# Reordering GpSimd's work in a fused attention and mixture-of-experts kernel: when h units are split, and when a tile's adds are awaited

## The diff under test

In the attention stage h units 2 and 3 are split before the low part of the queries is made, not after it. In the expert stage the wait for the landing of a tile's adds stands ahead of the issue of the next tile's adds, no longer behind its own issue, and ScalarE awaits the landing before it writes into a result buffer again. Gates and tokens are taken with one copy into a new buffer, and the tokens are turned into integers just ahead of the adds.

```diff
@@ attention, GpSimd
                     g.memset(q_tok[p][:, :, :, C_MH:C_ML + 1].bitcast(F32), 0.0).then_inc(q_tok_ready, 1)
+                split_h(2)
+                split_h(3)
+                if nxt2:
                     pool.wait_ge(q_tok_ready, 4 * (b + 2) + 3)
                     g.tensor_tensor(part(q_tok[p], 2), q_heads[p], part(q_tok[p], 0).bitcast(F32), ALU.subtract).then_inc(q_tok_ready, 1)
 
-                split_h(2)
-                split_h(3)
@@ experts, SyncE
-                row, used, read = sp.snap(row), sp.snap(n - 1), sp.snap(2 * (n - 1))
+                row, used, read = sp.snap(row), sp.snap(n - 1), sp.snap(n - 1)
@@ experts, GpSimd
-            def meta(i, p, w):
-                c = w // P
+            def take_meta(i, p, w):
                 hold(pool, passed, rows_ld[p], 16 * i + 16)
-                g.tensor_copy(gate_of[p][:, 0:c], rows[p][:, 0:c, D]).then_inc(meta_ready, 1)
-                g.tensor_copy(idx[p][:, 0:c], rows[p][:, 0:c, TOKEN]).then_inc(meta_ready, 1)
+                g.tensor_copy(meta[p][:, 0:w // P, :], rows[p][:, 0:w // P, D:D + 2]).then_inc(meta_ready, 1)
 
-            def add(i, p, w, part):
+            def add(i, p, w, landed):
                 n, m = 2 * i + p, w // P // 2
+                hold(pool, passed, meta_ready, n + 1)
+                g.tensor_copy(idx[p][:, 0:2 * m], meta[p][:, 0:2 * m, 1]).then_inc(idx_ready, 1)
+                hold(pool, passed, added, landed)
                 for k in range(2):
                     hold(pool, passed, y_ready, 2 * n + k + 1)
                     if k == 0:
-                        hold(pool, passed, meta_ready, 2 * n + 2)
+                        hold(pool, passed, idx_ready, n + 1)
                     for c in range(m * k, m * k + m):
                         g.indirect_dma_start(out, bass.IndirectOffsetOnAxis(ap=idx[p][:, c:c + 1], axis=0),
                                              y_out[p][:, c, :], None, compute_op=ALU.add).then_inc(added, 16)
-                hold(pool, passed, added, added_by(n + 1, part))
 
             def tile(i, p, part, w_before=T, w3=False, w_after=T):
                 before, after = ((i - 1, 1), (i, 1)) if p == 0 else ((i, 0), (i + 1, 0))
-                add(*before, w_before, part)
+                add(*before, w_before, added_by(2 * i + p - 1, part))
                 if w3:
                     w3_part(*after)
                 if w_after:
-                    meta(*after, w_after)
+                    take_meta(*after, w_after)
...
-            add(LAST, 0, HALF, 1)
+            add(LAST, 0, HALF, added_by(N - 1, 1))
+            pool.wait_ge(added, added_by(N, 1))
@@ experts, ScalarE
-            def put(i, p, w):
+            def put(i, p, w, part=None):
+                landed = added_by(2 * i + p - 1, part)
                 n, m = 2 * i + p, w // P // 2
-                act.wait_ge(meta_ready, 2 * n + 2)
+                act.wait_ge(meta_ready, n + 1)
+                wait_for(act, added, landed)
...
-                                            scale=gate_of[p][:, at:at + 1])
+                                            scale=meta[p][:, at, 0:1])
```

More of the change, by code:

```diff
@@ L1168, in expert_phase @@
         run_table = sb("run_table", [1, ROUTED, 2], I32)
-        idx, gate_of = two("idx", [P, TC], I32), two("gate_of", [P, TC])
+        idx, meta = two("idx", [P, TC], I32), two("meta", [P, TC, 2])
         rows = [rows0, sb("rows1", [P, TC, sh.ROW])]
@@ L1205, in expert_phase @@
         run_ready, sums_zero, entries_ready, table_ready = map(sem, "run_ready sums_zero entries_ready table_ready".split())
+        idx_ready = sem("idx_ready")
         passed, passed_sp, meta_ready, added = sem("passed"), sem("passed_load"), sem("meta_ready"), sem("added")
@@ L1211, in expert_phase, with added_by @@
         block = st.enter_context(nc.Block())
-        def added_by(n, part):
+        def added_by(n, part=None):
+            if isinstance(n, int):
+                part = 0 if n <= SINGLE else 1
             return 16 * (4 * n if part == 0 else 4 * SINGLE + 2 * (n - SINGLE))
@@ L1316, in tile @@
                 if w_after:
-                    meta(*after, w_after)
-            meta(0, 0, T)
-            meta(0, 1, T)
+                    take_meta(*after, w_after)
+            take_meta(0, 0, T)
+            take_meta(0, 1, T)
             tile(0, 1, 0)
@@ L1457, in tile @@
                         if not first:
-                            put(*before, w_before)
+                            put(*before, w_before, 0 if w == T else 1)
                         if not final:
```

## What the kernel has to compute

```python
x = x + xattn(ctx, layernorm(x), b, seq_len)          # keys at or beyond seq_len are masked
xn = layernorm(x)
shared = (silu(xn @ sw1) * (xn @ sw2)) @ sw3
w, idx = top_k(softmax(xn @ rw + rb), 2)              # 8 experts, w normalised to sum 1
gates = sum(w[..., None] * one_hot(idx, 8), axis=-2)
h = silu(einsum('btd,edh->beth', xn, ew1)) * einsum('btd,edh->beth', xn, ew2)
routed = einsum('betd,bte->btd', einsum('beth,ehd->betd', h, ew3), gates)
return x + shared + routed
```

## Baseline

| | before |
|---|---|
| median of 3 runs | 1929.21 us (1927.56 to 1933.32) |
| the profiled execution's own time | 1917.36 us |
| its span | 1915.5 us |
| mean granted clock of TensorE | 0.913 |
| busy PE / DVE / ACT / POOL | 88% / 64% / 51% / 50% of the span |
| PE busy in 700 to 1100 us (attention) | 353.59 of 400 us, clock 0.89 |
| PE busy in 1350 to 1650 us (whole tiles) | 300.00 of 300 us, clock 1.00 |
| PE busy in 1650 to 1800 us (mostly half tiles) | 119.80 of 150 us, clock 0.90 |
| PE busy in 1800 to 1915 us (half tiles, end) | 80.38 of 115 us, clock 0.83 |

### One profiled run, no edit

The page is one execution under the profiler, slowest core; times in us unless marked ns, Lnnn a source line. Parts: engine busy times, 40 slices in busy tenths (PEclk is TensorE's granted clock), DMA queues, the critical chain, the costliest instruction groups (busy, mean ns, idle before and its releaser), DMA issues. The chain is left out here.

```text
span 1915.5 us, 40585 instructions
## 1 busy us (share of the span) xinstructions
PE 1676.3 (88%) x12580; PEld 1400.9 (73%) x12580; DVE 1221.1 (64%) x2911; ACT 980.6 (51%) x1814; POOL 948.9 (50%) x1352
## 2 busy tenths in 40 slices
PE   5988888988889888889888948999999999987776
PEld 3776677776677676677676636888888888877776
DVE  6867767767767757767767745556555655554443
ACT  4745545545545544545445624555555555554443
POOL 5345466465465465555456345443444444354445
PEclk9989989888988888988889968999999999998888
DMA  6213223223223223223223236666666666555553
GB/s 226 79 56 111 79 68 120 77 77 110 77 76 111 76 69 108 88 66 121 72 71 106 95 121 195 153 159 151 133 160 157 143 140 162 144 123 139 141 141 62
DMA packets 164489, 218.56 MB, mean 114 GB/s; under 512 B 12492, under 2 KB 123596, under 8 KB 164428
## 3 DMA queue, kind: packets, MB, share of 16 engines
q1 hardware_dynamic: 136684, 181.20, 29.7%
q0 software_dynamic: 27744, 36.59, 11.3%
HBM read 141.09 MB, written 76.66 MB: 114 GB/s over the span
## 5 line engine op out<-in xcount | busy, mean ns | idle before, releaser
L658 DVE TENSOR_REDUCE negm<-s_ps 128x2 f32<-128x512 f32 x512 | 328.9, 684 | 56.2 <-PE s_ps L909 52.6
L1306 POOL DMA_INDIRECT out_rows<-y_out,idx x150 | 235.9, 1573 | 235.6 <-ACT y_out L1437 191.7
L845 ACT ACTIVATE prob<-st_ps 128x512 f32<-128x512 f32 x512 | 279.9, 602 | 77.7 <-PE st_ps L921 69.1
L857 ACT CAST k_rows<-tp 128x512 fp32r<-128x512 f32 x128 | 75.4, 589 | 302.3 <-PE tp L895 302.3
L1501 DVE TENSOR_TENSOR w_lo<-w_raw,w_hi 128x1024 fp32r<-128x1024 f32 x118 | 159.9, 1364 | 74.0 <-ACT w_hi L1428 74.0
L1364 PE MATMUL gate<-x_hi,w_hi 128*128 128x512 f32 (+1 forms) x360 | 140.4, 390 | 58.4 <-DVE h_full L1509 55.0
L1384 PE MATMUL y<-w_hi,h_hi 128*128 128x256 f32 x600 | 170.3, 284 | 4.6 <-DVE h_lo L1513 4.6
L1384 PE MATMUL y<-w_lo,h_hi 128*128 128x256 f32 x600 | 169.7, 283 | 0.0
L1384 PE MATMUL y<-w_hi,h_lo 128*128 128x256 f32 x600 | 169.5, 283 | 0.0
L909 PE MATMUL s_ps<-k_rows,q_rows 64*128 64x256 f32 x1024 | 147.8, 341 | 22.4 <-DVE negm L658 19.4
L1446 ACT ACTIVATE act_g<-gate 128x512 f32<-128x512 f32 (+1 forms) x180 | 95.1, 528 | 137.8 <-PE up L1364 137.4
(11 more groups left out here) (212 smaller groups left out, 4635.7 us busy)
## 6 DMA issues: line engine op xcount, KB each, us to landing
w_raw<-in_L_ffn_ew SPq DMA_DIRECT2D x129, 512.0 KB, 5.1
slot_rows<-zeros SPq DMA_DIRECT2D x43, 516.0 KB, 9.5
stages<-xn_rows SPq DMA_DIRECT2D x64, 258.0 KB, 5.1
c_in<-in_ctx SPq DMA_DIRECT2D x32, 512.0 KB, 4.9
rows<-slot_rows SPq DMA_DIRECT2D x28, 516.0 KB, 3.7
xn_rows<-xn SPq DMA_DIRECT2D x32, 258.0 KB, 2.7
x_in<-in_x SPq DMA_DIRECT2D x32, 256.0 KB, 4.9
x_res<-in_x SPq DMA_DIRECT2D x32, 256.0 KB, 2.8
```

The costliest lines, as they stand in the source:

```text
L658: v.tensor_reduce(negm[:, j, mine], s_ps[:, a * HALF:(a + 1) * HALF].rearrange("p (h s) -> p h s", h=2), AX.X, ALU.max, negate=True).then_ ...
L845: a.activation(prob[:, s % 4, cols], st_ps[:, cols], ACT.Exp).then_inc(exp_done, 1)
L1306: g.indirect_dma_start(out, bass.IndirectOffsetOnAxis(ap=idx[p][:, c:c + 1], axis=0), y_out[p][:, c, :], None, compute_op=ALU.add).then_in ...
```

## Timing with the edit

Faster: a run takes 9.8% less time than it did.

| | before | after |
|---|---|---|
| median | 1928.38 us (4 runs, 1925.74 to 1933.32) | 1740.23 us (4 runs, 1736.97 to 1744.34) |
| ratio, 95% interval | | 0.9023 (0.8994 to 0.9051) |
| span of the profiled execution | 1915.5 us | 1736.0 us |
| mean granted clock of TensorE | 0.913 | 0.965 |
| start to the last xn store (attention) | 1125.1 us | 970.3 us |

The kernel is faster by 188 us, far more than the 100 forecast. Of the 179.5 us by which the span fell, 154.8 lie in attention and 24.7 in the expert stage.

A forecast was written before the change was run, and what follows sets the result against it. The prediction took GpSimd to hold other engines back by its order, not its load, in both stages. From 1929 us it took 55 for attention and 45 for the half tiles: 1829 us, range 1785 to 1870.

The forecast's parts named there:

- 55 us for attention: Attention stage: of TensorE's 69 us waiting for the low parts of h, 55 us were to be gained.
- 45 us for the half tiles: Expert stage, 15 half tiles: earlier weight loads were to gain 45 us, between nothing for the clock and all TensorE's wait.
- TensorE's clock in attention was put at nothing: Attention stage: the 55 us counted waits alone; shorter pauses keeping the clock up were named only for the range's lower end.
- the low side: Whole kernel: the range's lower end, 1785 us, reached if shorter pauses also keep TensorE's clock up.
- these waits would go: Attention's feed-forward down projection: nearly all of TensorE's 69.0 us of waits, 2.5 us in each of 28 batches, would go.
- the query subtraction, now behind the splits, would not be late: Attention, GpSimd: unit 3 is split about 1.2 us after 884.8, before VectorE's query casts end, so the subtraction isn't late.
- 14 of 69: Attention: the part of the 69 us of waits not counted as gain, as some comes back as other waits.
- Nothing to be had in the whole tiles: Expert stage, whole tiles: no gain, as TensorE does not wait there.
- the wait for the landing of the adds held the weight loads: Half tiles: GpSimd's 91.0 us wait delays w3 and meta data, which gate loads; moved, loads start some 7 us earlier.
- VectorE's and ScalarE's own chain: Half tiles: work said to remain, beside TensorE's low clock after idling, once the load starts earlier; no size given.
- The way to the other side: Next issue's wait grows 4 us in each half tile and VectorE takes attention's gain: about 1935 us; slower 0.03.

## Looking back

### Why the prediction was wrong

The kernel became 188 us faster (ratio 0.9023), not 100; the time of 1740 us lies below the range of 1785 to 1870. The direction and both places were right. Both terms of the sum, 55 us for attention and 45 us for the half tiles, were mis-sized: the two stages fell by 154.8 and 24.7 us.

- **Main cause, and the step that failed: TensorE's clock in attention was put at nothing.** TensorE lost 69 us waiting for GpSimd's late low parts of h. The prediction took 55 of these and left the clock out of the sum; it stands only beside it, as what would reach the low side. In fact the pause cost more behind it than in it. Before, each pause was followed by some 7 us at 1.2 GHz; in one batch the 8 us behind it have a mean granted clock of 0.57. Over these 21 batches the change took 117 us: 48 of idle time, and 69 because the same 5,650 matmuls ran at 0.98 instead of 0.89 of the clock. With the order of the splits changed alone the kernel took 1763 us. That the pause was the cause was shown by filling it with 18 useless matmuls a batch while GpSimd stayed late: the clock rose to 0.97 and the time fell by 72 us, to 1853 us. The Trainium skill, TensorE: Matmul & The Clock Gate, section "HAM oscillation — how this bites in real kernels", tells of a wait that comes back in every tile and throttles the clock in every tile; the traces agree. The waits of its example last about 3 to 5 us, while here 1.7 and 0.7 us with three matmuls between were enough.
- **That these waits would go, and that the query subtraction, now behind the splits, would not be late: right.** TensorE's waits for the low parts of h went from 52.6 us in these 21 batches to nothing, and its idle time as a whole fell by 47.7 us, so 5 us came back as other waits. The prediction had set aside 14 of 69 for that, which was too much and hid a little more of the gain.
- **Nothing to be had in the whole tiles: right.** They take 17.55 us each before and after, TensorE busy throughout.
- **45 us in the half tiles: too much.** The expert stage gained 24.7 us. That the wait for the landing of the adds held the weight loads was right. The loads are issued 7.0 us behind the start of a tile's adds instead of 15.9, ScalarE's 43.1 us of waiting for weights fell away, and with the wait alone put back behind the issue the period of a half tile went from 12.7 to 15.0 us (1758 us). But GpSimd's split of w3, freed from that wait, now runs beside a subtraction of VectorE that takes 0.42 us alone and up to 3.57 us beside it, on the path to the next tile. In the old order it had run beside VectorE's split of the other weights, of which a pair took 3.7 us instead of 2.4. The prediction named "VectorE's and ScalarE's own chain" as what remains and did not ask what the moved GpSimd work would run beside. With the split of w3 given to VectorE all such subtractions took 0.42 to 0.44 us, the period fell to 10.1 us and the kernel to 1700 us; the expert stage was then some 65 us shorter than before the change. The Trainium skill, SBUF — State Buffer, section "Who interferes with whom", says that VectorE and GpSimd share a pair of ports which one instruction holds to its end while the other stands still. The 13 long subtractions, each of which ends 0.3 us behind the split, agree with it; which of the two had the ports first the rows do not show, as some of the long subtractions are recorded as starting ahead of the split (1654.71 and 1655.05 us).
- **The way to the other side**, adds that land so late that the next issue waits, and VectorE taking attention's gain: neither came. GpSimd waits 101 us ahead of the adds for ScalarE's results, not for landings, and TensorE's waits for VectorE's h went only from 20.8 to 24.1 us in the 21 batches.

What stays open: how short a pause must be for the clock to stay up. After the change TensorE still waits up to 1.5 us for VectorE's h, its clock is 0.98, and six short low stretches remain in the 21 batches; no run varied the length by itself. Nor was the collision in the half tiles taken away without moving the work, so how much of the 40 us between 1740 and 1700 us it alone costs is not shown.

### What to carry to other kernels

Price a wait of TensorE by the stretch behind it too: compare the granted clock and the count of matmuls per busy microsecond before the wait and after it, and add what the low stretch costs. Where VectorE and GpSimd both read SBUF, look in the timeline for what the moved instruction will run beside, not only whether its engine has time for it. To learn whether a pause or a late engine is the cost, fill the pause with useless work and leave the engine late.

### What the runs showed of the hardware

TensorE paused for 1.7 and 0.7 us with three matmuls between. The 8 us behind that ran at a mean of 0.57 of the clock although TensorE was busy in all of them, and 504 extra matmuls in such pauses made the kernel 72 us faster. A float32 subtraction of 128x256 with both inputs in SBUF went from 0.42 to 3.54 us beside a GpSimd subtraction of 128x1024 of 2.91 us.
